# Attention scores as three fp32r passes over high and low parts, with the second batch's keys kept in DRAM

### What is the reference?

```python
# layer 0: 8 heads of 64
x1 = x + mha(layernorm(x), layernorm(ctx), W_qkv, b_qkv, W_o, b_o)
U  = (layernorm(x1) @ W_in.T + b_in) @ Bmat
s  = silu(s @ A.T) + U[t]                 # scan over 2048 tokens, state of 64
x  = x1 + states @ Cmat + (program_probs.mean(1) @ W_prog.T + b_prog)
# layer 1: 16 heads of 64, masked keys
q, k, v = x @ Wq + bq, ctx @ Wk + bk, ctx @ Wv + bv
scores  = where(mask == 0, -inf, q @ k.T / 8)      # 154 keys
x = layernorm(softmax(scores) @ v @ Wo + bo + x) * gamma + beta
```

### Which lines change?

- `kbd` becomes fp32r with a high and a low part, and the queries `qT` become a pair of tensors. ScalarE writes the high part of the queries with the bias (QE), VectorE the low part (a new step QL, once a pair); the factor -1/8 is moved into the weights `wq`. The score product calls `product`: three fp32r passes.
- Layer 1 holds the keys of one batch only. Those of the second are made in the scan stage, stored to DRAM from there, and loaded pair by pair during the last block of the first batch (a new step KL).
- In the scan stage the weights Wo and Wq pass one after the other through a staging buffer of their own; Wo is no longer loaded in layer 0, and VectorE splits Wo after the fifth key job and Wq after the eighth, where it split both before any value job.
- Context columns are laid out by batch (main and rest together), with a copy of the rests.
- The places are written as tables; apart from QL and KL they are the same.

```diff
+UNIT = (dict(S=-3.0, M=-2.7, E=-2.4, NR=-1.6, NP=-1.5, PT=0.1, PH=0.2, PL=0.5),) * 2
+PAIR = (dict(Q=-6.8, QE=-6.2, QL=-5.9, PV=2.2, OH=2.8, OL=3.1),) * 2
...
+        if layer and k // per_block == BLK_PER_BATCH:
+            add(at - UNITS * per_block + 1.5, "KL", k)
...
-        kbd=sb(f"kbd{tag}", [P, BATCH, pairs, PAIRW], F32),
+        kbd=sb(f"kbd{tag}", [P, BATCH if tag == "0" else 1, pairs, 2, PAIRW], F32R),
...
+def keys_high(nc, x, bias, dst):
+    return nc.scalar.activation(dst, x, ACT.Identity, bias=bias)
+
+def keys_low(nc, x, bias, dst, high):
+    return nc.vector.scalar_tensor_tensor(out=dst, in0=x, scalar=bias, in1=high.bitcast(F32), op0=ALU.add, op1=ALU.subtract)
+
+def head_keys(l, u, e, part, batch):
+    return l["kbd"][HD * e:HD * e + HD, batch, u, part, KEYS * e:KEYS * e + KEYS]
...
-        split_weight(nc, dve, [w[:] for w in l0["wq"]], wt[:, 0], done)
+        split_weight(nc, dve, [w[:] for w in l0["wq"]], wt[:, 0], done, scale=-SCALE)
...
 # scan_and_prepare_layer1
+            elif before < FIRST_VALUES:
+                pe.wait_ge(keys_kept, before - 3 + 1)
...
+        sp.dma_start(sto, a["Wo"].rearrange("(k p) n -> p k n", p=P)).then_inc(wo_in, 16)
         sp.wait_ge(split, 2)
         sp.dma_start(stq, a["Wq"].rearrange("(k p) n -> p k n", p=P)).then_inc(wq_in, 16)
+        sp.wait_ge(keys_kept, U)
+        for part in range(2):
+            for half in range(2):
+                sp.dma_start(k_dram[:, :, part, half, :], late[:, :, part, half, :]).then_inc(k_out, 16)
+        sp.wait_ge(k_out, 16 * 4)
...
-        dve.wait_ge(keep["room_in"], 16 * 3)
-        split_weight(nc, dve, [w[:] for w in l1["wo"]], sto, done)
+        for n in before_ends:
+            keep_keys(n)
         dve.wait_ge(h_ready, BATCH + BATCH * (ROUNDS - 1) * CHUNK)
         nc.vector.tensor_copy(ends[:], state[0:STATE, :, :, CHUNK - 1]).then_inc(ends_kept, 1)
-        dve.wait_ge(wq_in, 16)
-        split_weight(nc, dve, [w[:] for w in l1["wq"]], stq, done)
...
+        split_after = (3 + 4, 3 + U - 1)
+        for n in early[len(before_ends):]:
+            (keep_keys if n < FIRST_VALUES else keep_values)(n)
+            if n == split_after[0]:
+                dve.wait_ge(wo_in, 16)
+                split_weight(nc, dve, [w[:] for w in l1["wo"]], sto, done)
+            if n == split_after[1]:
+                dve.wait_ge(wq_in, 16)
+                split_weight(nc, dve, [w[:] for w in l1["wq"]], stq, done, scale=-SCALE)
...
 # run_layer
-    qt = sb(name("qT"), [P, QUERIES, BLOCK], F32)
+    qt = [sb(name(f"qT_{x}"), [P, QUERIES, BLOCK], F32R) for x in ("high", "low")]
...
+            elif it.kind == "KL":
+                u = n % per_block
+                sp.wait_ge(s["scores_ready"], UNITS * (n - per_block + 1))
+                for e in range(2):
+                    sp.dma_start(head_keys(l, u, e, slice(0, 2), 0).bitcast(F32),
+                                 l["kbd_dram"][HD * e:HD * e + HD, u].rearrange("p s a x -> p s (a x)")).then_inc(keys_in[u], 16)
...
-                nc.tensor.matmul(S[it.nth % 2][:, 0:PAIRW], qt[:, n % QUERIES, P * j:P * j + P],
-                                 l["kbd"][:, batch_of(block_of(n)), n % per_block, :], start=True, stop=True).then_inc(
+                product(nc, S[it.nth % 2][:, 0:PAIRW], [q[:, n % QUERIES, P * j:P * j + P] for q in qt],
+                        [l["kbd"][:, resident, n % per_block, part, :] for part in range(2)], start=True, stop=True).then_inc(
                     s["scores_ready"], 1)
...
-                nc.scalar.activation(qt[:, n % QUERIES, :], bank_of["Q", n, 0][:, 0:BLOCK], ACT.Identity, scale=-SCALE,
-                                     bias=l["nbq"][:, u:u + 1]).then_inc(s["Q_drained"], 1)
+                nc.scalar.activation(qt[0][:, n % QUERIES, :], bank_of["Q", n, 0][:, 0:BLOCK], ACT.Identity,
+                                     bias=l["nbq"][:, u:u + 1]).then_inc(s["q_high"], 1)
...
+            elif it.kind == "QL":
+                u = n % per_block
+                dve.wait_ge(s["q_high"], n + 1)
+                nc.vector.scalar_tensor_tensor(out=qt[1][:, n % QUERIES, :], in0=bank_of["Q", n, 0][:, 0:BLOCK],
+                                               scalar=l["nbq"][:, u:u + 1], in1=qt[0][:, n % QUERIES, :].bitcast(F32),
+                                               op0=ALU.add, op1=ALU.subtract).then_inc(s["Q_drained"], 1)
```

More of the change, by code:

```diff
@@ L34 @@
 GAP = 32
-CW = 2 * MAIN + 2 * GAP
+SECOND = MAIN + GAP
+CW = 2 * SECOND
 HD = 64
 PAIRW = 2 * KEYS
-SECOND = MAIN + GAP
-PW = 2 * (SECOND + REM)
+PW = 2 * SECOND
 V_LOW, V_REST, VW = 3 * HD, 6 * HD, 6 * HD + P
@@ L94, in __init__ @@
         self.nth, self.bank, self.before = 0, None, None
+UNIT = (dict(S=-3.0, M=-2.7, E=-2.4, NR=-1.6, NP=-1.5, PT=0.1, PH=0.2, PL=0.5),) * 2
+PAIR = (dict(Q=-6.8, QE=-6.2, QL=-5.9, PV=2.2, OH=2.8, OL=3.1),) * 2
+QUAD = (dict(WO=2.4, each=1.0, RD=6.2),) * 2
+TILE = (dict(XT=(-8.6, -8.4), XH=(-8.3, -8.0), XL=(-8.0, -7.7), LD=(-17, -16), LN=(-13, -11.5), LP=(-12, -10.5), LR=(1, 2), BI=(4.7, 8.7)),
+        dict(XT=(-8.6, -8.4), XH=(-8.3, -8.0), XL=(-8.0, -7.7), LD=(-17, -16), SS=(-13.5, -12), SD=(-13, -11.5), BI=(-5.3, -3.3)))
+DONE = (dict(RN=0.1, RP=0.35, RQ=1.35, RS=2.35, YT=2.4, YH=2.7, YL=3.0, ST=3.5, U=4.4, UE=5.0),
+        dict(RN=0.1, RP=0.35, RQ=1.35, RS=2.35, RT=3.35, ST=4.5))
 def places(layer):
@@ L103, in places @@
     for k in range(slots):
+        at = UNITS * k
         for t in range(UNITS):
[L105 to L119, removed]
+            for kind, off in UNIT[layer].items():
+                add(at + t + off, kind, k, t)
+        for kind, off in PAIR[layer].items():
+            add(at + off, kind, k)
+        if layer and k // per_block == BLK_PER_BATCH:
+            add(at - UNITS * per_block + 1.5, "KL", k)
+    quad = QUAD[layer]
     for h in range(slots // GROUP):
@@ L123, in places @@
             for c in range(GROUP):
-                add(at + 2.4 + GROUP * j + c, "WO", h, GROUP * j + c)
-            add(at + 6.2 + GROUP * j, "RD", h, j)
+                add(at + quad["WO"] + GROUP * j + quad["each"] * c, "WO", h, GROUP * j + c)
+            add(at + quad["RD"] + GROUP * j, "RD", h, j)
     for n in range(NBLK):
@@ L128, in places @@
         for j in range(TILES):
[L129 to L156, removed]
+            for kind, offs in TILE[layer].items():
+                add(at + offs[j], kind, n, j)
+            done = at + UNITS * per_block + quad["RD"] + GROUP * j
+            for kind, off in DONE[layer].items():
+                if kind not in ("U", "UE") or j == TILES - 1:
+                    add(done + off, kind, n, 0 if kind in ("U", "UE") else j)
     put.sort(key=lambda x: x.at)
@@ L213, in build @@
             with ExitStack() as cr:
-                keep["room"] = cr.enter_context(nc.sbuf_tensor("room", [P, 3, KC * 2 * D], F32, side="right"))
+                keep["room"] = cr.enter_context(nc.sbuf_tensor("room", [P, 2, KC * 2 * D], F32, side="right"))
                 with ExitStack() as c0:
@@ L226, in build @@
                         run_layer(nc, cw, sem, 0, keep, l0, a["x"], scratch,
-                                  [a[w].rearrange("(k p) n -> p k n", p=P) for w in ("Wk", "Wv", "Wo")])
+                                  [a[w].rearrange("(k p) n -> p k n", p=P) for w in ("Wk", "Wv")])
                 sb1, _ = makers(nc, c1)
@@ L230, in build @@
                 l1 |= dict(
-                    mask=sb1("mask", [P, BATCH, 2, KEYS], F32),
+                    kbd_dram=nc.dram_tensor("kbd1_dram", (P, 2 * KC, 2, 2, KEYS // 2), F32, kind="Internal").ap(),
+                    mask=sb1("mask", [P, BATCH, KEYS], F32),
                     gamma=sb1("gamma", [P, D], F32),
@@ L258, in attention_tensors, with by_batch @@
     )
[L261 to L271, removed]
+def keys_high(nc, x, bias, dst):
+    return nc.scalar.activation(dst, x, ACT.Identity, bias=bias)
+def keys_low(nc, x, bias, dst, high):
+    return nc.vector.scalar_tensor_tensor(out=dst, in0=x, scalar=bias, in1=high.bitcast(F32), op0=ALU.add, op1=ALU.subtract)
+def by_batch(x):
+    return x[:, 0:CW].rearrange("p (b k) -> p b k", b=BATCH)[:, :, 0:KEYS]
+def head_keys(l, u, e, part, batch):
+    return l["kbd"][HD * e:HD * e + HD, batch, u, part, KEYS * e:KEYS * e + KEYS]
 def main_values(l, b, first, low):
@@ L288, in scatter_rest, with evacuate_context, context_tile @@
                 yield l["v"][row:row + REM, b, first:first + KC, V_REST + HD * e:V_REST + HD * e + HD], src
-def context_columns(group):
-    return slice(group * MAIN, group * MAIN + (MAIN if group < BATCH else 2 * GAP))
+def evacuate_context(nc, bank, ct, rest, group):
+    if group < BATCH:
+        return nc.scalar.activation(ct[:, :, SECOND * group:SECOND * group + MAIN], bank[:].rearrange("p (k c) -> p k c", k=KC), ACT.Copy)
+    x = bank[:, 0:KC * 2 * GAP].rearrange("p (k c) -> p k c", k=KC)
+    for b in range(BATCH):
```

(112 more changed lines are left out.)

14 lines of the change are left out of this document (7 added, 7 removed).

### Where does the old version spend its time?

The page is one execution under the profiler, slowest core; times in us unless marked ns, Lnnn a source line. Parts: engine busy times, 40 slices in busy tenths (PEclk is TensorE's granted clock), DMA queues, the critical chain, the costliest instruction groups (busy, mean ns, idle before and its releaser), DMA issues.

```text
span 1344.7 us, 26775 instructions
## 1 busy us (share of the span) xinstructions
PE 1275.0 (95%) x8011; PEld 1070.2 (80%) x8011; DVE 799.8 (59%) x2660; ACT 749.7 (56%) x2572; POOL 755.0 (56%) x1432
## 2 busy tenths in 40 slices
PE   5879999999999959979999999999999999999996
PEld 3568888888888845448888888888888888888884
DVE  5446666666666545256656666665666666666663
ACT  2446666666666525336556565655565565556552
POOL 4057877877877750024456645654664566456555
PEclk9979999999999978989999999999999999999999
DMA  7034222122121122020001001100000010010000
GB/s 225 2 124 165 72 64 79 48 72 71 51 77 49 50 68 72 0 63 1 9 25 33 9 25 32 33 9 25 33 23 18 25 33 9 25 33 33 9 9 32
DMA packets 37691, 61.73 MB, mean 46 GB/s; under 512 B 9797, under 2 KB 10053, under 8 KB 37549
## 3 DMA queue, kind: packets, MB, share of 16 engines
q1 hardware_dynamic: 31884, 57.80, 13.5%
q10 hardware_dynamic: 5665, 2.22, 0.7%
HBM read 43.23 MB, written 16.78 MB: 45 GB/s over the span
## 4 chain that ended last, share of the span: by engine, by line
PE 54%; DVE 1%; POOL 1%; ACT 0%; issue 0%; POOLq 0%; DVEq 0%; ACTq 0%
PE bank L192 11%; PE bank L193 11%; PE bank L194 11%; PE bank L928 10%; PE bank L936 6%; PE bank L910 2%; PE bank L946 1%; PE bank L947 1%; PE bank L903 1%; POOL ring_l L1145 0%; DVE ring_l L1078 0%; DVE probsT_low_l L1072 0%; POOL ring_l L1135 0%; ACT probs_l L1009 0%; DVE stats_l L1023 0%
## 5 line engine op out<-in xcount | busy, mean ns | idle before, releaser
L1120 POOL TENSOR_TENSOR normed_l<-probs_l,inv_l 128x256 f32<-128x256 f32 x384 | 236.5, 616 | 394.8 <-DVE inv_l L1068 394.4
L992 ACT ACTIVATE probsT_high_l<-bank 128x384 fp32r<-128x384 f32 x384 | 189.3, 493 | 307.8 <-PE bank L936 307.6
L1009 ACT ACTIVATE probs_l<-bank,least_l 128x154 f32<-128x154 f32 x768 | 292.0, 388 | 55.4 <-DVE least_l L1061 36.0
L928 PE MATMUL bank<-kbd,qT_l 128*128 128x308 f32 x768 | 261.4, 422 | 0.4 <-ACT probs_l L1009 0.4
L1072 DVE TENSOR_TENSOR probsT_low_l<-bank,probsT_high_l 128x384 fp32r<-128x384 f32 x384 | 210.2, 547 | 47.8 <-ACT probsT_high_l L992 47.1
L192 PE MATMUL bank<-xT_high_l,wq_high 128*128 128x256 f32 x768 | 233.1, 304 | 3.3 <-DVE xT_low_l L1041 3.3
L194 PE MATMUL bank<-xT_high_l,wq_low 128*128 128x256 f32 x768 | 216.6, 282 | 0.0
L193 PE MATMUL bank<-xT_low_l,wq_high 128*128 128x256 f32 x768 | 216.4, 282 | 0.0
L936 PEld LDWEIGHTS bank<-ident,normed_l 128*128 128x128 f32 x1152 | 149.5, 140 | 77.5 <-issue 7.7
L1061 DVE CUSTOM_DVE_ANT_0 bank<-bank,mask 128x154 f32<-128x154 f32 x512 | 152.7, 340 | 84.1 <-PE bank L928 83.0
L936 PE MATMUL bank<-ident,normed_l 128*128 128x128 f32 x1152 | 188.4, 273 | 0.2 <-POOL normed_l L1124 0.2
(11 more groups left out here) (179 smaller groups left out, 2492.2 us busy)
## 6 DMA issues: line engine op xcount, KB each, us to landing
fresh_l<-in_x_dram SPq DMA_DIRECT2D x32, 256.0 KB, 2.8
ring_l<-in_x_dram SPq DMA_DIRECT2D x32, 256.0 KB, 3.0
x_dram<-out_l SPq DMA_DIRECT2D x32, 256.0 KB, 3.2
ring_l<-x_dram SPq DMA_DIRECT2D x32, 256.0 KB, 2.7
y_dram<-ring_l SPq DMA_DIRECT2D x32, 256.0 KB, 2.0
room<-in_W_qkv_dram SPq DMA_DIRECT2D x3, 1024.0 KB, 13.6
room<-in_Wk_dram SPq DMA_DIRECT2D x1, 2048.0 KB, 8.2
room<-in_Wv_dram SPq DMA_DIRECT2D x1, 2048.0 KB, 8.1
```

Of the source, the lines that this page charges most:

```text
L928: nc.tensor.matmul(S[it.nth % 2][:, 0:PAIRW], qt[:, n % QUERIES, P * j:P * j + P], l["kbd"][:, batch_of(block_of(n)), n % per_block, :], s ...
L992: nc.scalar.activation(pt[0][:, n % 2, :, P * j:P * j + P], by_chunk(PT[it.nth % 2], 3), ACT.Copy).then_inc(s["pt_high"], 1)
L1009: last = nc.scalar.activation(probs[:, it.nth % PROBS, SECOND * h:SECOND * h + KEYS], S[it.nth % 2][:, KEYS * h:KEYS * h + KEYS], ACT.Exp, ...
L1120: nc.gpsimd.tensor_tensor(y[:, 0:2 * P].rearrange("p (h k) -> p h k", h=2), mains, by.unsqueeze(2).to_broadcast([P, 2, MAIN]), ALU.mult)
```

### How fast was the old version?

| | |
|---|---|
| time, median of 3 | 1346.68 us |
| profiled execution: its own time, its span | 1346.52 us, 1344.7 us |
| TensorE matmul busy (PE) | 1275.0 us, 95% |
| TensorE weight load busy (PEld) | 1070.2 us, 80% |
| VectorE busy (DVE) | 799.8 us, 59% |
| ScalarE busy (ACT) | 749.7 us, 56% |
| GpSimd busy (POOL) | 755.0 us, 56% |

### What happened to the run time?

The kernel needs nearly the same time, 0.32% more.

The changed kernel takes 1349.74 us (median of nine runs, 1349.23 to 1351.93), the kernel before 1346.54 us in the same runs: a ratio of 1.0032, 95% interval 1.0021 to 1.0042. It is 0.3% slower, where 29 us less had been forecast. The profiled execution spans 1347.4 us against 1344.7.

A forecast was written before the change was run, and what follows sets the result against it. The prediction took TensorE to set the pace in both attention layers: 1346.7 us, less 36 for the score product, plus 8 for the stage between the layers and layer 0's preparation, gives 1318 us, range 1304 to 1332 us.

The forecast's parts named there:

- The fp32r passes take 0.142 us each, 0.095 us less a unit, 36 us in all: Score product on TensorE: three 308-column fp32r passes, 0.425 us, replace 0.52 us of fp32, saving 36 us over 384 units.
- The strongest way to the other side: Score product: a 308-column pass takes 0.26 us as in fp32, adding 0.26 us a unit, time 1455 us.
- VectorE has the room: Attention layers: making the low queries adds 192 VectorE instructions, 0.4 us in a pair of 5.5 us, which VectorE can absorb.
- 6 us on the stage between the layers: Stage between the layers: VectorE's low keys and later splits of both weights, ahead of the values ending it, add 6 us.
- 1 to 2 us on the preparation of layer 0: Preparation of layer 0, before its attention: the change was put at 1 to 2 us more.
- the parked keys cost nothing: Layer 1: reloading the second batch's keys from DRAM has a whole block's time and adds 0 us.

### Why was the prediction wrong?

The main cause of the outcome: the change does save TensorE about 35 us in the score product, but the new VectorE step that makes the low part of the queries holds back a PSUM bank at the start of nearly every block, 0.85 us each time, because it and the eviction before it stand in the queues of their engines behind the split of the next block's transposes. With those two steps put ahead of that split and nothing else changed, the kernel took 1324.2 us, 0.9858 of the 1343.1 us that the kernel before took beside it (0.9841 to 0.9874), where the changed kernel takes 1.0032 of it. (Query products, value products and transposes share three PSUM banks in turn, and each waits until the last one's result has been read out.)

- "The fp32r passes take 0.142 us each, 0.095 us less a unit, 36 us in all" was right. The passes start 0.14 us apart, a unit's score product went from 0.52 to 0.43 us, and 384 x 0.09 is 35 us. With one fp32 matmul put back and all else kept, the kernel took 28 us more; the rest lies in waits that are shorter at that pace. The strongest way to the other side that the prediction named, 0.26 us for a pass, did not come about.
- "VectorE has the room" is the step that failed: the prediction put the cost of the added step in the layers at nothing. VectorE's busy share did allow for it: 427 of 704 us of layer 1 before, 476 after (the step took 0.48 us, not 0.4, in a pair of 5.8 us, not 5.5, which changes nothing here). The prediction asked how much work the engine has, not what the result holds back meanwhile and what stands in front of it in the queue. The query product's bank used to be free after ScalarE's split of the transposes and its eviction, which at the start of a block ended 0.05 us before the bank was wanted. Now it is free after ScalarE's split of the transposes (0.60 us), VectorE's split of the transposes (0.69 us, with the eviction of 0.47 us beside it on ScalarE) and the new step (0.48 us), one behind the other. In most pairs that is early enough, since the bank's next user comes one to one and a half pairs later. At the start of a block two groups of transposes take two of the three banks, the value product gets the query product's bank half a pair later, and 0.85 us are lost: 29 times, 25 us.
- The same step lies in a second chain that the prediction didn't look at, from the last output product of a block in layer 0 over the residual addition, the statistics and GpSimd's scaling to the transposes of the normalised tile. Before, GpSimd finished at 314.09 us what TensorE read at 314.49 us, so there were 0.4 us to spare at most; 0.48 us more of VectorE's time and a faster TensorE turned that into a wait of 0.43 us in 12 blocks, some 5 us. With the low queries left out, so that VectorE does nothing for them, the wait is gone, GpSimd has 0.15 us to spare with TensorE as fast, and the kernel took 1318.5 us. With the query split put forward in both, placing the residual addition ahead of it too did nothing (1323.5 against 1324.2 us), as the statistics were still behind it.
- "6 us on the stage between the layers" was too much: it took 136.7 us against 135.8, 0.9 us more. The splits of the weights, 6.7 us each, did come later, but VectorE had about 3 us of idle time between one key job and the next. "1 to 2 us on the preparation of layer 0" was right: 1.8 us. That the parked keys cost nothing fits the traces: the blocks of layer 1 take 45.7 us, also those around the reload (all but the first and the last). No run took the parking away by itself.

The prediction also left out something that it could not see: a query product, whose passes did not change, takes 0.02 us more than before (1.48 to 1.50 us on average in layer 0, 1.49 to 1.51 in layer 1, from its start to that of what follows), some 4 us in 192 pairs. It does so as well with one fp32 matmul put back for the scores, so it is not the passes that do it; the cause stays open.

Sum: -35 + 25 + 5 + 4 + 0.9 + 1.8 is 1.7, measured +2.7 in the spans. One us stays unassigned.

The Trainium skill, page Perfetto Trace Analysis, section Tensor Engine Instruction, says that ScalarE, VectorE and GpSimd are strict FIFO. The trace agrees for two of them: ScalarE sat idle for 0.96 us ahead of a split whose input had not come, while the eviction behind it had its input, and on VectorE the query split started 0.27 us after its own input was there, when the split ahead of it was nearly done.

### What carries over to other kernels?

Where a buffer's release moves from one engine to a chain of two, ask at every place of the schedule, the irregular ones at block borders first, who is the buffer's next user and how soon it comes; a busy share of 61% says nothing of that. In an in-order queue, put the step that frees a bank for the engine that sets the pace ahead of one that waits for later input. And when an expected gain is missing, compare the time of one block with the sum of its starts: here a single distance, 1.10 us in place of 0.25, explained most of it.

### What did the runs show of the hardware?

A 308-column fp32 matmul leaves two records and holds the array for 0.52 us, 0.26 us each, which is 2.0 cycles a column at the full clock of 2.4 GHz; an fp32r pass takes 0.142 us, 1.1 cycles a column. By these rows fp32 costs 3.7 times one fp32r pass, so that three passes come out a sixth cheaper. The Trainium skill, page FP8 and Floating Point Precision, section TensorE Precision Notes, gives true FP32 as four passes through the array. The trace agrees roughly in the time, 4.05 cycles a column, though it shows only two records.

A matmul wait can be larger than the profile's idle time for it: the row says 0.61 us idle, the starts say 0.85 us lost, since the record before covers its own latency.

The start of a record is not always where the work before it ends. The first fp32r pass of the scores behind the transposes of a block takes 0.22 us to the next start where it is 0.14 us elsewhere (901.62 to 901.84 us). But the transposes ahead of it then take 0.79 us, where they took 0.87 us ahead of the fp32 matmul. From the first transpose to the end of the scores it is 1.30 us (900.83 to 902.13) against 1.39 us before (893.31 to 894.70): the three passes save 0.09 us there as well. So what a product costs is compared over a stretch with the same neighbours on both sides.
